# Routing's rows normalised by ScalarE instead of VectorE, and half of the blank rows written from ScalarE's queue

### What does this kernel compute?

```python
xn = (x - mu) * rsqrt(var + EPS) * ln_gamma + ln_beta      # x is layer-normed already
abel_out = gelu(xn @ abel_w + abel_b)                      # dense branch
logits = xn @ moe_gate_w + moe_gate_b                      # 8 experts
topw, topi = top_k(logits, 2); topw = softmax(topw)
moe_out = sum over the 2 chosen e of topw_e * (gelu(xn @ ew1[e] + eb1[e]) @ ew2[e] + eb2[e])
for i in range(3): moe_out = moe_out @ expm(gens[i])
gate = sigmoid(concat(abel_out, moe_out) @ gc_w + gc_b)
return x + abel_out * (1 - gate) + moe_out * gate
```

### What was edited?

VectorE keeps the small factors of a group; the four row operations that apply them become ScalarE activations with a scale and a bias for each row. ScalarE normalises groups 0 and 1 before its loop, and group g + 2 at the end of pass g. Four of the eight blocks of blank rows are issued by ScalarE's queue after its last Exp of the routing.

```diff
-                    def normalise(g):
+                    def factors(g):
                         u, q = g % 2, g % nrm.ring
                         v.wait_ge(nrm.root_ok, g + 1 if g < 4 else 3 + g // 2)
                         after(v, res_ok, GT * (g - 1))
...
-                        v.wait_ge(nb_ok, 3 * (g + 1))
-                        for t in range(GT):
-                            v.tensor_scalar(xh[:, g * GT + t, 0:C], xs[:, g * GT + t, :], nrm.root[q][:, 1, t:t + 1],
-                                            nb[u][:, 1, t:t + 1], ALU.mult, ALU.add).then_inc(xh_ok, 1)
...
-                    normalise(0)
+                    factors(0)
                     statistics(2)
-                    normalise(1)
+                    factors(1)
                     statistics(3)
...
                         if g + 2 < NG:
-                            normalise(g + 2)
+                            factors(g + 2)
...
                     sp.wait_ge(tails_ok, 1)
-                    for e in range(E):
+                    for e in range(0, E, 2):
                         at = sp.value_load(tails[0:1, e:e + 1], min_val=e * REGION, max_val=e * REGION + T)
                         sp.dma_start(xg[bass.ds(at, P), :], zero[:]).then_inc(padded, 16)
...
                 @block.scalar
                 def _(act):
+                    def normalise(g):
+                        u, q = g % 2, g % nrm.ring
+                        act.wait_ge(nb_ok, 3 * (g + 1))
+                        for t in range(GT):
+                            act.activation(xh[:, g * GT + t, 0:C], xs[:, g * GT + t, :], ACT.Identity, scale=nrm.root[q][:, 1, t:t + 1],
+                                           bias=nb[u][:, 1, t:t + 1]).then_inc(xh_ok, 1)
+
+                    normalise(0)
+                    normalise(1)
                     for g in range(NG + 1):
...
                             act.activation(ab[:, tiles(g - 1), :].rearrange("p t c -> p (t c)"), psum(4, 2), ACT.Gelu
                                            ).then_inc(gelu_ok, 1)
+                        if g + 2 < NG:
+                            normalise(g + 2)
                     act.wait_ge(d_ok, NG)
                     act.activation(dtop, dtop, ACT.Exp).then_inc(ed_ok, 1)
+                    act.wait_ge(tails_ok, 1)
+                    for e in range(1, E, 2):
+                        at = act.value_load(tails[0:1, e:e + 1], min_val=e * REGION, max_val=e * REGION + T)
+                        act.dma_start(xg[bass.ds(at, P), :], zero[:]).then_inc(padded, 16)
```

### What does the profiler show before the change?

How to read it: one execution, slowest core, us unless ns; L and a number is a source line. 1 busy time by engine, 2 the same in 40 slices (tenths; PEclk the granted TensorE clock), 3 DMA queues, 4 the chain that set the end, 5 groups by cost and what they waited for, 6 DMA issues and landing times. The chain is left out here.

```text
span 1410.5 us, 25901 instructions
## 1 busy us (share of the span) xinstructions
PE 1137.2 (81%) x7112; PEld 988.3 (70%) x7113; DVE 876.6 (62%) x2780; ACT 497.6 (35%) x953; POOL 413.0 (29%) x478
## 2 busy tenths in 40 slices
PE   6796896982699999953799989997970999999930
PEld 5663674872589888952689878896860888888920
DVE  6536764887366666636776667545774566666648
ACT  1011562342244444421333333332431434444435
POOL 3001110477344444420000000001676334444410
PEclk9898997697799999986899999998885999999975
DMA  9400242258543333333011101000466753433347
GB/s 287 150 0 0 98 162 100 77 207 267 179 151 90 105 90 90 89 101 137 0 46 46 46 5 42 1 0 1 167 232 208 240 189 106 134 105 102 105 173 239
DMA packets 75432, 161.11 MB, mean 114 GB/s; under 512 B 11270, under 2 KB 36562, under 8 KB 75354
## 3 DMA queue, kind: packets, MB, share of 16 engines
q1 hardware_dynamic: 54794, 104.93, 21.8%
q0 software_dynamic: 19776, 54.45, 12.9%
q10 hardware_dynamic: 784, 0.79, 0.2%
HBM read 88.66 MB, written 71.47 MB: 114 GB/s over the span
## 5 line engine op out<-in xcount | busy, mean ns | idle before, releaser
L1451 PE MATMUL bank<-ew,rows 128*128 x852 | 300.1, 352 | 4.8 <-DVE rows L1086 3.1
L1452 PE MATMUL bank<-low_in,rows 128*128 x852 | 273.1, 321 | 0.0
L1453 PE MATMUL bank<-ew,rows 128*128 x852 | 272.8, 320 | 0.0
L1238 POOL DMA_INDIRECT results<-xh x142 | 141.6, 997 | 298.2 <-DVE xh L1114 284.3
L1451 PEld LDWEIGHTS bank<-ew,rows 128*128 128x128 f32 x852 | 161.8, 190 | 18.5 <-issue 11.6
L1453 PEld LDWEIGHTS bank<-ew,rows 128*128 128x128 f32 x852 | 161.3, 189 | 11.8
L1452 PEld LDWEIGHTS bank<-low_in,rows 128*128 128x128 f32 x852 | 162.3, 191 | 6.1
L1333 ACT ACTIVATE xh<-bank 128x512 f32<-128x512 f32 x142 | 85.0, 599 | 224.9 <-PE bank L1453 224.9
L606 POOL TENSOR_TENSOR work<-work,mhalf 128x8 f32<-128x8 f32 (+1 forms) x20 | 37.9, 1894 | 404.7 <-DVE work L599 404.7
L1123 DVE TENSOR_TENSOR rows<-bank,rows 128x512 fp32r<-128x512 f32 x142 | 98.2, 692 | 91.9 <-ACT rows L170 74.3
L1219 POOL DMA_INDIRECT slots_in<-xh,work x128 | 127.4, 995 | 49.4 <-issue 36.5
(11 more groups left out here) (317 smaller groups left out, 2031.3 us busy)
## 6 DMA issues: line engine op xcount, KB each, us to landing
xh<-slots_in POOLq DMA_DIRECT2D x142, 129.0 KB, 2.6
low_in<-low SPq DMA_DIRECT2D x32, 512.0 KB
xh<-results SPq DMA_DIRECT2D x14, 1032.0 KB, 5.3
residual<-xs SPq DMA_DIRECT2D x16, 512.0 KB, 6.3
dense<-ab SPq DMA_DIRECT2D x16, 512.0 KB, 6.5
xs<-residual SPq DMA_DIRECT2D x16, 512.0 KB, 4.7
ab<-dense SPq DMA_DIRECT2D x9, 512.0 KB, 6.3
xs<-in_L_attn_a_x_dram SPq DMA_DIRECT2D x4, 1024.0 KB
```

The lines of the kernel that those rows point to most:

```text
L1238: pool.indirect_dma_start(out=yg, out_offset=bass.IndirectOffsetOnAxis(ap=back[j % RING], axis=0), in_=yr[j % RING], in_offset=None).then_ ...
L1451: pe.matmul(o, hi, f32r(high(c)), start=(c == 0), stop=False)
L1452: pe.matmul(o, hi, f32r(low(c)), start=False, stop=False)
L1453: last = pe.matmul(o, lo, f32r(high(c)), start=False, stop=(stop and c == chunks[-1]))
```

### What were the times without the change?

| what | before |
|---|---|
| profiled execution, time | 1412.15 us |
| its span | 1410.5 us |
| TensorE matmul busy | 1137.2 us (81%) |
| VectorE busy | 876.6 us (62%) |
| ScalarE busy | 497.6 us (35%) |
| GpSimd busy | 413.0 us (29%) |
| mean granted TensorE clock | 0.899 of full |

### Did it help?

Change in run time: +0.84%.

The changed kernel took 1423.68 us (median of 4 runs, 1422.49 to 1425.91) against 1412.18 us for the kernel before in the same series (4 runs, 1410.81 to 1412.97). The ratio is 1.0084, with a 95% interval of 1.0068 to 1.0100: slower by 9.6 to 14.1 us. The profiled execution's span went from 1410.5 to 1421.3 us, +10.8.

What follows compares the result with a forecast made beforehand. GpSimd's scatter of rows into slots was taken to bound the kernel where the change acts. Terms of 5.8 + 5 + 1.5, about +12 us, gave 1424 us, between 1416 and 1433.

Steps and rivals of the forecast that it cites:

- Delay of TensorE's products of group 1 in the second routing: Second routing: group 1's lifting waits behind normalising group 2, so TensorE's routing and dense products begin 5.8 us later.
- The same delay taken over to group 1's scatter: Second routing: everything up to group 1's scatter on GpSimd follows TensorE's later start, about +5.8 us.
- The first routing: Same order in the first routing; group 1's slots were ready 0.8 us before GpSimd's start, so about +5 us.
- A separate 1 to 2 us for TensorE's low clock: TensorE waits longer and may stay at its low clock, adding 1 to 2 us.
- The loop of later groups hidden behind GpSimd: Later groups: choice through routing takes 9.5 to 10 us, just hidden by GpSimd's 10.2 us if TensorE stays fast.
- The row work on ScalarE: Per group, four row operations added to ScalarE at about 590 ns each, against 420 ns on VectorE.
- The blank rows: The halved blank rows end before the last scatter in both versions, so they change nothing.
- VectorE's relief: Second routing: VectorE loses four 420 ns row operations per group but has slack after group 1, so small gain.
- The way to the other side: VectorE's freed time shrinks scatter gaps by 4 us per routing, start costs nothing: about 1404 us; faster given 6%.

### Why was the prediction right, and where a step of it was off?

**The main cause.** ScalarE works through its list in order, and the change puts the normalising of group 2 ahead of the lifting of group 1. Group 2's factors wait for VectorE's choice of group 0, so the lifting waits with them. In the second routing ScalarE idled 4.79 us and then worked 2.07 us on rows that nobody needed yet; group 1's rows, turned by 998.66 us, were lifted only at 1003.86 us. GpSimd's scatters bound the routing, and until group 1's first scatter they have nothing to hide this behind: the experts' first load came 6.55 us later in the first routing and 4.42 us later in the second, 11.0 us together. With ScalarE given only group 2 of eight, the kernel took 1421.13 us against 1412.51 before; with VectorE keeping groups 0 to 3 and ScalarE given 4 to 7, it took 1410.37 us. With all groups on ScalarE but each normalised behind the logits of the group ahead of it, it took 1416.79 us, and the loss in the second routing was gone. "Trainium Architecture — The Big Picture" of the Trainium skill (section "Inside one NeuronCore") says that each engine has its own instruction stream and that only semaphores tie them. The trace agrees: the 5.2 us from the end of the turning to the lifting went to what stood ahead of it in ScalarE's stream.

**Delay of TensorE's products of group 1 in the second routing, forecast as 5.8 us: right.** Counted from GpSimd's first square root of the routing, they began 19.71 us in, against 13.87 before: +5.84 us. Of this 1.4 us was already in group 0's first scatter. The forecast had about 1.2 us there, because group 0's lifting now stands behind group 1's normalising. The size was near, but that reason gave only about 0.4 us: ScalarE began the lifting 0.42 us after group 0's rows were turned, 0.04 us before the change. Another 0.7 us came from group 0's own normalising, which takes ScalarE 2.08 us for four tiles where VectorE took 1.38 us, and the rest from VectorE's choice and slots of group 0, which took 4.50 us in place of 4.18.

**The same delay taken over to group 1's scatter: a little too large.** It came 4.76 us later, since the stretch of 32 products took 8.63 us in place of 9.71.

**The first routing, forecast as about 5 us: too small, 6.6 us.** The forecast took the 5.8 us of the second routing and took off 0.8 us of slack, by which slots were ready before GpSimd was done with its square roots. Two things were off. First, the square roots were not fixed: they need the statistics of group 5, these need an attention product, and it stands in TensorE's list behind the very products that the change delays. The roots moved from 278.76 to 285.17 us, the slots were again ready 0.8 us before the scatter, and so the slack hid nothing. Second, the products of group 1 were 6.35 us later there and not 5.8, and their stretch took 9.57 us in place of 9.34.

**A separate 1 to 2 us for TensorE's low clock: no such cost showed.** Over the two routings the granted clock was 0.71 and 0.72, against 0.73 and 0.72 before. In the second routing it was 0.57 from 1001 to 1013 us and 1.00 from 1015 to 1020 us, so the products that set group 1's scatter ran mostly at the lower of the two levels (1.2 and 2.4 GHz), as before. "TensorE: Matmul & The Clock Gate" of the Trainium skill (section "Part 1: The HAM clock gate") has the same two levels; the trace agrees: 1.00 of full speed is the upper one, and 0.57 over 12 us is a mean not far above half, the lower one. All gate and dense products of both routings took 113.0 us in place of 101.7, but the loss was complete by group 1's first scatter, and behind it GpSimd was the slower chain. So the forecast was 5.8 + 5 + 1.5 = 12.3 us and the traces show 4.4 + 6.6 + 0 = 11.0 us. That the sum came so near the measured 11.5 us (the difference of the medians) is in part luck: one term too small was made up by two too large.

**The loop of later groups hidden behind GpSimd: right, but its length was not.** Choice, factors, normalising, lifting and products of a group were forecast to come round every 9.5 to 10 us, just under GpSimd's 10.2 us per group. In the second routing ScalarE normalised group 4 10.2 us after group 3, and groups 5, 6 and 7 after another 9.7, 11.0 and 11.4 us. Before it made group 6's factors, VectorE waited for GpSimd's own square roots, which ended at 1044.90 us. Still, from group 2 on GpSimd waited 0.3 us at a time: it was far enough behind. The kernel with groups 4 to 7 on ScalarE, at 1410.37 us, shows that this part costs nothing.

**The row work on ScalarE, forecast as 590 ns for a tile: right, 589 ns.** "ScalarE: Activation LUTs" of the Trainium skill (section "What ACT_TABLE_LOAD costs") gives 186 ns plus 0.833 ns for each column, and about 93 ns for each scale or bias read through a pointer; for 256 columns and two pointers that is an estimate of 585 ns, and the trace agrees.

**The blank rows, forecast to be off the path: right.** With all eight blocks of blank rows written by SyncE the changed kernel took 1424.26 us against 1423.68, less than the runs scatter. But the margin shrank: in the second routing the issues ran from 1060.68 to 1070.36 us before, 14.9 us ahead of the last scatter at 1085.24, and from 1081.6 to 1086.8 us with the change, 9.5 us ahead of the last scatter at 1096.34.

**VectorE's relief, forecast as a small gain: smaller still.** VectorE's work fell by 23.1 us. GpSimd's 64 scatters of the first routing took 63.4 us against 63.8, with the same 0.3 us between two. The way to the other side, a faster kernel, counted on 4 us of gaps between scatters in each routing that would shrink. No such gaps were there: of GpSimd's 6.9 us of waits for slots in the second routing before, 4.00 us stood ahead of group 0's first scatter and 2.61 us ahead of group 1's. The kernel with VectorE relieved of groups 4 to 7 gained 0.1% (interval 0.01% to 0.21%).

### What carries over to other kernels?

When an operation moves to another engine, ask what stands behind it in that engine's list, and what its inputs wait for; the time per operation comes second. Work for a later group must not stand ahead of a short step that an earlier group is waiting for, unless its inputs are surely ready. A wait late in a pipeline is free as long as another chain beside it stays the slower one. In the first two groups, before that chain has work, the same wait is paid. Slack against a second wait counts only if that wait does not hang on the same delayed work.

### What did the runs show that was not expected?

With all groups normalised by ScalarE, but one pass later, behind the next group's logits, the kernel took 1416.79 us. This mended the second routing wholly (110.28 us from the first square root to the first load, 110.54 before) and made the first one worse than the change had (126.46 against 124.76). There it gave TensorE a 2.12 us wait ahead of the turning of each group from group 3 on, and 7.60 us for the 32 products behind group 3's turning, where the change with its longer but fewer stalls had 3.62 + 1.95 = 5.57 us. The granted clock was 0.68 against 0.89 from 283 to 313 us. GpSimd waited 5.11 us ahead of group 2's scatters, which with the change it did not. Whether the waits or the slower clock they went with cost more there was not separated.
